# A sign convolution with residual: four chunks per unit instead of sixteen, three units loaded ahead instead of two, and work of the next unit issued within the present one

**Profile.** The page is one execution under the profiler, slowest core; times in us unless marked ns, Lnnn a source line. Parts: engine busy times, 40 slices in busy tenths (PEclk is TensorE's granted clock), DMA queues, the critical chain, the costliest instruction groups (busy, mean ns, idle before and its releaser), DMA issues.

```text
span 1434.1 us, 32447 instructions
## 1 busy us (share of the span) xinstructions
PE 817.3 (57%) x12800; PEld 781.5 (54%) x12800; DVE 866.2 (60%) x1062; ACT 530.2 (37%) x1281; POOL 4.2 (0%) x18
## 2 busy tenths in 40 slices
PE   0857554567544576555775446764547755557751
PEld 0856554566544566544665436664546654456651
DVE  6867555667545676455975446764556654567652
ACT  0524432334433344333344223443333442334440
POOL 1000000000000000000000000000000000000000
PEclk9987777887777887777887778876778777788776
DMA  9899999999999999999999999999999999999996
GB/s 229 193 297 301 314 298 294 310 295 303 297 294 291 294 294 298 296 295 299 290 292 284 294 281 313 301 302 277 302 297 280 296 300 298 302 296 306 299 275 180
DMA packets 819816, 414.30 MB, mean 289 GB/s; under 512 B 16524, under 2 KB 819340, under 8 KB 819676
## 3 DMA queue, kind: packets, MB, share of 16 engines
q1 hardware_dynamic: 819676, 412.14, 102.4%
HBM read 206.55 MB, written 205.52 MB: 287 GB/s over the span
## 4 chain that ended last, share of the span: by engine, by line
SPq 86%; DVE 4%; issue 4%; PE 2%; DMA 1%; ACT 1%; DVEq 0%; ACTq 0%
SPq L101 49%; SPq L105 37%; PE conv L223 2%; DVE slots L282 2%; DMA slots<-x_dram 1%; DVE signs L271 1%; DVE bands L264 1%; ACT unread L177 1%; SPq L131 1%; PE averages L203 0%; DVE bands L240 0%; DVEq L42 0%; ACT stats L169 0%; DVEq L306 0%; ACTq L176 0%
## 5 line engine op out<-in xcount | busy, mean ns | idle before, releaser
L223 PE MATMUL conv<-signs,bands 112*128 112x112 fp8e4 x12288 | 768.2, 224 | 39.3 <-DVE signs L271 10.8
L223 PEld LDWEIGHTS conv<-signs,bands 112*128 112x128 fp8e4 x12288 | 721.5, 103 | 67.2 <-issue 55.0
L177 ACT ACTIVATE unread<-slots 112x896 uint8<-112x896 f32 x512 | 481.7, 942 | 600.3 <-DMA slots<-x_dram 600.3
L271 DVE TENSOR_SCALAR signs<-slots,stats 112x896 fp8e4<-112x896 f32 x512 | 348.0, 685 | 466.0 <-ACT stats L169 466.0
L282 DVE TENSOR_TENSOR slots<-slots,conv 112x896 f32<-112x896 f32 x512 | 550.9, 1087 | 63.0 <-PE conv L223 62.6
L203 PE MATMUL averages<-stats,averager 112*112 112x2 f32 x512 | 96.9, 259 | 549.2 <-ACT unread L177 549.2
L203 PEld LDWEIGHTS averages<-stats,averager 112*112 112x112 f32 x512 | 85.0, 213 | 556.9 <-ACT unread L177 520.6
L169 ACT COPY stats<-averages 112x2 f32<-112x2 f32 x256 | 41.0, 160 | 268.5 <-PE averages L203 268.5
L177 ACT ACTIVATION_READ_ACCUMULATOR unread<-slots 112x1 f32 x512 | 95.8, 187 | 0.0
L264 DVE TENSOR_TENSOR bands<-mask,pattern 112x672 uint32<-112x672 uint32 x32 | 26.1, 855 | 0.0
L243 DVE TENSOR_SCALAR bands<-bands 112x6144 f32<-112x6144 f32 x1 | 3.4, 3360 | 10.4 <-DMA bands<-kern_dram 10.4
(11 more groups left out here) (5 smaller groups left out, 0.5 us busy)
## 6 DMA issues: line engine op xcount, KB each, us to landing
slots<-x_dram SPq DMA_DIRECT2D x512, 392.0 KB, 6.0
out_dram<-slots SPq DMA_DIRECT2D x512, 392.0 KB, 5.7
bands<-kern_dram SPq DMA_DIRECT2D x6, 126.0 KB
bands<-kern_dram SPq DMA_DIRECT2D x2, 84.0 KB
bands<-kern_dram SPq DMA_DIRECT2D x2, 42.0 KB
```

The costliest lines, as they stand in the source:

```text
L177: nc.scalar.activation(unread[:, g % 2, :, :], slots[:, slot, :, g * GC:(g + 1) * GC], ACT.Copy, accum_out=stats[:, slot, g:g + 1]).then_i ...
L223: product = nc.tensor.matmul(sums_to[:, c, 0:W], bands[:, at:at + FULL], signs[:, g % SIGN_BUFS, c // QC, dw:dw + W, c % QC], start=dw == ...
L271: nc.vector.tensor_scalar(signs[:, g % SIGN_BUFS, :, 1:W + 1, :], slots[:, slot, :, g * GC:(g + 1) * GC].rearrange("p w (q c) -> p q w c", ...
```

**Timings so far.**

| what | before |
|---|---|
| median of 3 runs | 1435.78 us (1435.23 to 1444.61) |
| profiled execution, its time / its span | 1435.78 us / 1434.1 us |
| DVE busy | 866.2 us, 60% |
| PE busy | 817.3 us, 57% |
| ACT busy | 530.2 us, 37% |
| moved by DMA | 414.30 MB, mean 289 GB/s |
| packets under 2 KB (512 B and more) | 819340 less 16524 |

**Computes.**

```python
g = x.reshape(B, H, W, 32, 8)
m = jnp.mean(g, axis=(1, 2, 4), keepdims=True)
s = jnp.var(g, axis=(1, 2, 4), keepdims=True)
v = ((g - m) / jnp.sqrt(s + eps)).reshape(x.shape)
xq = jnp.where(v >= 0, 1, -1)              # ste_sign
kq = jnp.where(kernel >= 0, 1, -1)         # kernel is (3, 3, 256, 1)
out = x + conv(xq, kq, strides=1, padding="SAME", feature_group_count=256)
```

**Change tried.** A unit is moved in 4 chunks of 1.57 MB (28 columns) instead of 16 of 0.39 MB. All three slots are loaded at the start, and a slot is refilled with unit u + 3 behind its own stores: the load of chunk k waits until the store of chunk k of the same slot has landed, and is issued after the store of chunk k + 1. The turns run in a loop. TensorE issues the first averages of unit u + 1 before the last convolutions of unit u, and VectorE makes the first two signs of unit u + 1 ahead of the last two additions of unit u.

```diff
--- before.py
+++ after.py
@@ -20,12 +20,13 @@
 GROUPS = HC // GC
 UNITS = HALVES * IMAGES
 SLOTS = 3
-CHUNKS = 16
+CHUNKS = 4
 CW = W // CHUNKS
-FIRST_CHUNKS = 4
-LOAD_LEAD = 2
+FIRST_CHUNKS = 1
+STORE_LEAD = 1
 PAIR = 2
 PAIRS = GROUPS // PAIR
+MEAN_LEAD = 2
 LEAD = 2
 SIGN_BUFS = 4
 CONV_BUFS = 3
@@ -105,16 +106,16 @@
                 sp.dma_start(dram_chunk(out, u, j),
                              slots[:, slot, j * CW:(j + 1) * CW, :]).then_inc(stored[slot][j], 16)
 
-            def turn(u):
-
-                ahead = u + LOAD_LEAD
+            def turn(u, slot, round_, refill):
+
                 sp.wait_ge(added, GROUPS * (u + 1))
-                for j in range(CHUNKS):
-                    store(u, u % SLOTS, j)
-                    if ahead < UNITS:
-                        if ahead >= SLOTS:
-                            sp.wait_ge(stored[ahead % SLOTS][j], 16 * (ahead // SLOTS))
-                        load(ahead, ahead % SLOTS, j)
+                for j in range(CHUNKS + STORE_LEAD):
+                    if j < CHUNKS:
+                        store(u, slot, j)
+                    k = j - STORE_LEAD
+                    if refill and k >= 0:
+                        sp.wait_ge(stored[slot][k], 16 * (round_ + 1))
+                        load(u + SLOTS, slot, k)
 
             for j in range(FIRST_CHUNKS):
                 load(0, 0, j)
@@ -131,11 +132,16 @@
                     sp.dma_start(rows[:, places[0]:places[-1] + 1, :],
                                  src.unsqueeze(0).to_broadcast([H // PERIOD, len(places), TC])
                                  ).then_inc(taps_loaded, 16)
-            for u in range(LOAD_LEAD):
+            for u in range(SLOTS):
                 for j in range(FIRST_CHUNKS if u == 0 else 0, CHUNKS):
                     load(u, u, j)
-            for u in range(UNITS):
-                turn(u)
+            refills = UNITS - SLOTS
+            rounds = refills // SLOTS
+            with sp.Fori(0, rounds) as r:
+                for s in range(SLOTS):
+                    turn(r * SLOTS + s, s, r, True)
+            for u in range(rounds * SLOTS, UNITS):
+                turn(u, u % SLOTS, u // SLOTS, u < refills)
             for s in range(SLOTS):
                 for j in range(CHUNKS):
                     sp.wait_ge(stored[s][j], 16 * len(range(s, UNITS, SLOTS)))
@@ -204,13 +210,15 @@
                                  stats[:, slot, q * PAIR:(q + 1) * PAIR],
                                  start=True, stop=True).then_inc(averages_ready, 1)
 
-            def unit(u, slot, after_first=True):
+            def unit(u, slot, after_first=True, last=False):
                 half = u // IMAGES
-                pair_averages(u, slot, 0)
                 for g in range(GROUPS):
                     n = u * GROUPS + g
-                    if g % PAIR == 0 and g + PAIR < GROUPS:
-                        pair_averages(u, slot, g // PAIR + 1)
+                    if g % PAIR == PAIR - MEAN_LEAD:
+                        if g < GROUPS - MEAN_LEAD:
+                            pair_averages(u, slot, g // PAIR + 1)
+                        elif not last:
+                            pair_averages(u + 1, (slot + 1) % SLOTS, 0)
                     pe.wait_ge(bands_ready, half * GROUPS + g + 1)
                     pe.wait_ge(signs_ready, n + 1)
                     if after_first or g >= CONV_BUFS:
@@ -227,13 +235,14 @@
                                                        start=dw == 0, stop=dw == TAPS - 1)
                     product.then_inc(conv_ready, 1)
 
+            pair_averages(0, 0, 0)
             unit(0, 0, after_first=False)
             lead = (UNITS - 2) // SLOTS * SLOTS
             with pe.Fori(0, lead // SLOTS) as r:
                 for s in range(SLOTS):
                     unit(r * SLOTS + s + 1, (s + 1) % SLOTS)
             for u in range(lead + 1, UNITS):
-                unit(u, u % SLOTS)
+                unit(u, u % SLOTS, last=u == UNITS - 1)
 
         @block.vector
         def _(dve):
@@ -282,18 +291,21 @@
                 nc.vector.tensor_tensor(here, here, buffer[0:H, :, 0:W].rearrange("p c w -> p w c"),
                                         ALU.add).then_inc(added, 1)
 
-            def unit(u, slot, build_next=False):
-                for g in range(LEAD):
-                    sign(u, slot, g)
+            def unit(u, slot, build_next=False, last=False):
                 for g in range(GROUPS):
-                    if g + LEAD < GROUPS:
-                        sign(u, slot, g + LEAD)
+                    ahead = g + LEAD
+                    if ahead < GROUPS:
+                        sign(u, slot, ahead)
+                    elif not last:
+                        sign(u + 1, (slot + 1) % SLOTS, ahead - GROUPS)
                     add(u, slot, g)
                     if build_next:
                         build(1, g)
 
             for g in range(GROUPS):
                 build(0, g)
+            for g in range(LEAD):
+                sign(0, 0, g)
             unit(0, 0)
             first = IMAGES - 1
             loops = (first - 1) // SLOTS
```

**Outcome.** Run time went up by 5.1%.

| | before | after |
|---|---|---|
| median | 1437.96 us (1435.23 to 1444.61, 4 runs) | 1511.64 us (1506.46 to 1519.59, 4 runs) |
| span of the profiled execution | 1434.1 us | 1509.9 us |
| mean rate over the span | 289 GB/s | 274 GB/s |

The change makes the kernel slower: ratio 1.051, 95% interval 1.045 to 1.0571, about +74 us.

A forecast was written before the change was run, and what follows sets the result against it. The prediction took the kernel to be bound by its transfers: 1436 us, less 16 net for closed queue gaps, plus 45 for coarser alternation, gave 1465 us, with 1412 to 1525 us in 8 of 10 cases.

The forecast's parts named there:

- Transfers bound the kernel, compute has room: Where the change acts: DMA engines busy throughout; per unit, about 45 us, DVE works only about 28 us.
- Two gaps of the queue: At 58 to 66 and 1396 to 1407.5 us: both close, 10 + 11 = 21 us, less 3 + 2 us; net -16 us.
- The next unit's averages and signs, issued early, save nothing: At the change of units: work reaching into the next unit saves nothing more, as DVE and PE already wait for data.
- Coarser alternation loses part of what mixing gives: In the 29 refilled units, 372 MB: fully in phase 1383 us instead of 1248, +135 us; a third taken, +45 us.
- One stretch of one direction is one chunk: In the mixed stream: one 1.57 MB chunk nearly fills the 1.7 MB in flight, so engines mostly go in one direction.
- The rival, a rate that stays at 298 GB/s with 1420 us: In the mixed stream: no mixing lost, only the gaps count, faster by 1.1%; faster by over 1% given 0.37.

**Why the prediction was right in its direction and wrong in its size.**

The forecast was 1465 us, 29 us more than before; measured were 1511.64 us, about 74 us more. That lies within the stated 1412 to 1525 us, but the rise is two and a half times the one forecast.

The main cause of the slowdown is that stores and loads alternate too coarsely. The kernel is bound by its transfers; between 300 and 1200 us they ran at 294 GB/s before and at 279 after, with the same bytes in packets of 512 bytes. With the sixteen small chunks of before and only the order of issue changed, four stores and then four loads, the kernel took 5.2% more. With everything of the change kept but the chunks small again, and stores and loads alternating one by one across the turns, it took 1.55% less than before, and the same queue ran at 297 GB/s.

- *Transfers bound the kernel, compute has room.* Right. VectorE's work stayed at 866 to 867 us in both profiles, while the rate fell; and the variants with the highest and the lowest rate between 300 and 1200 us, 297 and 266 GB/s, took 0.9845 and 1.0879 of the time before.
- *Two gaps of the queue, 21 us, go away, for 5 us of slower reads and writes alone: net -16 us.* Right in its mechanism and about in its size. The gaps are closed in the trace, and the kernel that keeps this part and alternates finely took 0.9845 of the time before, -22 us, with an interval of -14 to -31 us. In the changed kernel itself the start gave back nothing: its first 19.3 MB in packets of 512 bytes were moved 0.3 us earlier than before, against 6.6 us earlier with small chunks. Its reads of 1.57 MB at a time ran at 214 to 247 GB/s after 24 us, and those of 0.39 MB at 250 to 267. The prediction had taken 260 for them, so some 6 us of the loss lie here.
- *The next unit's averages and signs, issued early, save nothing.* Not told apart by a run of its own; they are in the kernel with -22 us, of which the gaps were priced at 16, so little is left for them; the interval of that run doesn't exclude a few us.
- *Coarser alternation loses part of what mixing gives.* Right, and the cause, but mis-sized: this is the step that failed. The full loss was priced at 135 us, from 269 GB/s in one direction and 298 alternated, and a third of it taken, 45 us, "as the engines run partly out of step". What the runs showed in its place: the changed kernel and the one with small chunks in the one-by-one order differ by 1.051 less 0.9845, that is 0.0665 of 1438 us, about 96 us. Some 6 of them are the slower loads at the start, which leaves about 90 us, two thirds of the full loss. By the rates of the middle alone, 279 GB/s against 297, the prediction's 372 MB take 81 us more. The third had no row behind it, and the landings would have bounded it: of one store, the first and the last of the 16 engines are apart by 1.7 us (before) to 2.0 us (after), while a chunk of 1.57 MB takes over 5 us. By this estimate nothing can mix for nearly two thirds of each chunk. That the engines' directions are what counts is the reading that fits all runs; no trace shows the direction of a packet.
- *One stretch of one direction is one chunk.* This was assumed, and the order of issue in the diff says otherwise. At a turn the lagging load puts the last two loads in a row and then the first two stores, 3.1 MB each. With these double stretches taken out, by carrying the lag of the loads over the turns, the same chunks took 1.023 of the time before instead of 1.051: some 40 of the 96 us lie at the turns, and some 55 us in the chunk size (1.023 less 0.9845), the slower loads at the start included.
- *The rival, a rate that stays at 298 GB/s with 1420 us.* It is what the kernel would have done with small chunks: 0.9845 of 1438 us is 1416 us. It fell on the size of the chunks and their order, not on the gaps.

Not forecast was what the changed profile suggests: half of the chain of waits lies on landings of stores, and SyncE waits 162.9 us for them. With the load two chunks behind its store these waits are gone, and the kernel took 8.8% more than before, as three loads and three stores then stand in a row at a turn. In two kernels practically without these waits, one chunk in a row at the turns took 1.023 of the time before and three in a row 1.0879. Halfway lies about 1.055, an estimate, and the changed kernel, with two in a row and the waits, took 1.051. The waits stand beside the cause, they aren't it.

The Trainium skill, page "DMA: Bandwidth & Descriptors", section "Rules for kernel authors", recommends 128 partitions and at least 1 MiB per DMA for the highest bandwidth. This case, with 112 partitions, goes against the size: in the kernel before, transfers of 0.39 MB made into ones of 1.57 MB, and nothing else, cost 3.1%. The measurement decides: where both directions shared one queue, what counted was how finely they alternate, as four small stores and then four small loads cost 5.2% with every transfer as it was.

**What to carry to other kernels.**

Where loads and stores share one queue and it is the bound, write down the order in which they are issued, turns between units included, and look for the longest run of one direction. Compare its time with how far the engines' landings of one transfer are apart. A run that is several times longer is priced near the rate of one direction alone: here over 5 us against 2 us cost about two thirds of what mixing gives. A deeper preload is worth its slot for the gaps it closes at the ends, if the fine alternation is kept; and a wait that newly leads the chain is tested by removing it before it is called the cause.

**What the runs showed of the hardware that was not expected.**

- Fine alternation is faster than either direction alone. Before, loads alone ran at 258 to 263 GB/s (24 to 56 us) and stores alone at 272 to 287 (1411 to 1427 us), but alternated in 0.39 MB pieces both ran at 294 to 297. With 1.57 MB pieces, as far as issue and landing times place them, a store began at 340 to 347 GB/s and fell to about 250, and a load held 230 to 270.
- Reads alone depend on the chunk, with packets of 512 bytes in both sizes. From 24 to 36 us pieces of 0.39 MB ran at 249 to 258 GB/s in four kernels, and pieces of 1.57 MB at 231 to 247 in the four others. The small ones were faster on either chip of the experiments: 249 and 255 against 231 and 239 on the first, 254 against 245 on the second. No run tells why.
- A loop of SyncE with 96 transfers in its body stood still for 5.4 to 7.7 us at each of eight jumps, and the rate fell to 89 GB/s for 3 us at one of them. With 24 transfers in the body the engine went on after 0.2 us, at each of eight jumps of the changed kernel.
